# Folding a pointwise convolution into the 3x3 weights on the chip, with its bias as border products

### Which function is being tuned?

```python
x = x + splat(group_norm(x))            # stage 1: products with a 21x21 Gaussian per pixel, clipped to 0..1
t = haar_subbands(group_norm(x))        # stage 2: [4, 128, 48, 48], subbands transposed
t = conv2d(t, dw_w, dw_b, groups=128, pad=1)   # depthwise 3x3
t = conv2d(t, pw_w, pw_b, pad=0)               # pointwise, 128 -> 128
t = conv2d(t, cv_w, cv_b, pad=1)               # full 3x3, 128 -> 128, zero padding of the pointwise result
x = x + inverse_haar(gelu(t))           # exact gelu
```

### What does the change do?

The pointwise weights are multiplied into the nine 3x3 tap matrices on the chip (`merge`), in f32, inside the last splat tile. The depthwise result is then split in f16 halves directly from SBUF, the first by ScalarE and the second by VectorE, and the convolution reads those. Padding applies to the pointwise result, whose bias therefore contributes less at the borders: the bias is added whole (`offsets`), and small products of `beta` with a mask take away the taps that fall outside. TensorE now runs all five groups of an image one after the other.

```diff
+VS = 128.0
+BR = 41
...
+def border_table():
+    table = np.zeros((P, 3 * PATCH + 1), np.float32)
+    for t in range(TAPS):
+        outside = np.zeros((3, PATCH), bool)
+        for k, row in enumerate((0, 1, PATCH - 1)):
+            for col in range(PATCH):
+                r, c = row + t // 3 - 1, col + t % 3 - 1
+                outside[k, col] = not (0 <= r < PATCH and 0 <= c < PATCH)
+        for p in (t, 32 + t):
+            table[p, :3 * PATCH] = -VS * outside.reshape(-1)
+            table[p, 3 * PATCH] = VS
+    return table
...
-        W_BANKS = [[8, 9], [0, 1, 2, 3], [4, 5, 6, 7]]
+        W_BANKS = [[0, 1, 2, 3], [4, 5, 6, 7], [8]]
+        MERGE_WEIGHTS = (3, 11)
+        SUM_OFFSETS = (3, CH - 1)
...
             def sums(t, h0, h1):                       # GpSimd
                 pool.wait_ge(x1_done, 2 * (t + 1))
+                if t == 2:
+                    pool.wait_ge(merged, len(W_BANKS))
...
-            def pointwise_hi(b):                       # ScalarE
+            def depthwise_hi(b):
+                if b == 1:
+                    act.wait_ge(splat_done, TILES * NG)
+                if b >= 2:
+                    act.wait_ge(cv_done, NG * (b - 1))
                 for g, (r0, r1) in enumerate(GROUPS):
-                    act.wait_ge(pw_done, n + 1)
-                    act.activation(u[:, b % 2, 0, r0:r1, :], bank_pw[g]..., ACT.Identity, bias=ubias)
+                    if g < NG - 1:
+                        act.wait_ge(dw_done, (NG - 1) * b + g + 1)
+                    else:
+                        act.wait_ge(dw_pool, b + 1)
+                    act.activation(u[b % 2][0][:, r0:r1], depth(b)[:, r0:r1], ACT.Copy).then_inc(u_hi_done, 1)
...
             for m, taps in enumerate(W_BANKS):
                 act.wait_ge(wtr_done, m + 1)
+                n = len(taps) * P
+                act.activation(cvt[:, taps[0] * P:taps[0] * P + n], bank_tr[m][:, 0:n], ACT.Copy).then_inc(cvt_done, 1)
+            clip_low(3, 1)
+            for m, taps in enumerate(W_BANKS):
+                act.wait_ge(merged, m + 1)
+                n = len(taps)
+                if m == len(W_BANKS) - 1:
+                    act.activation(beta[:, :], bank_tr[m][0:BR, BETA_AT:BETA_AT + P], ACT.Copy).then_inc(beta_hi, 1)
+                act.activation(cv_t[:, 0, taps[0]:taps[0] + n, :]..., bank_tr[m][:, 0:n * P], ACT.Copy).then_inc(w_hi_done, 1)
...
+            def merge():                               # TensorE
+                for m, taps in enumerate(W_BANKS):
+                    pe.wait_ge(cvt_done, m + 1)
+                    n = len(taps) * P
+                    last = pe.matmul(bank_tr[m][:, 0:n], pwc[:, 0:P], cvt[:, taps[0] * P:taps[0] * P + n],
+                                     start=True, stop=True)
+                    if m < len(W_BANKS) - 1:
+                        last.then_inc(merged, 1)
+                for t in range(TAPS):
+                    last = pe.matmul(bank_tr[-1][0:BR, BETA_AT:BETA_AT + P], ubt[:, TAPS - 1 - t:TAPS - 1 - t + BR],
+                                     cvt[:, P * t:P * (t + 1)], start=(t == 0), stop=(t == TAPS - 1))
+                last.then_inc(merged, 1)
+            def sum_offsets():
+                pe.wait_ge(mask_done, 1)
+                pe.wait_ge(w_lo_done, len(W_BANKS))
+                pe.wait_ge(beta_done, 1)
+                pe.matmul(bank_tr[-1][:, OFFSET_AT:OFFSET_AT + 1], beta[:, :], mask[:, 3 * PATCH:MASK_W],
+                          start=True, stop=True).then_inc(offset_sum, 1)
...
-            def pointwise(q, b2):
...
+            def border(o, g):
+                r0, r1 = GROUPS[g]
+                rows = [(r0 == 0, 0, 0), (r1 == PATCH, r1 - r0 - 1, 2)]
+                for there, row, k in rows:
+                    if there:
+                        pe.matmul(o[:, row, :], beta[:, :], mask[:, k * PATCH:(k + 1) * PATCH],
+                                  start=False, stop=False, skip_group_check=True)
+                h0, h1 = (1 if r0 == 0 else 0), r1 - r0 - (1 if r1 == PATCH else 0)
+                sides = mask[:, PATCH:2 * PATCH:PATCH - 1].unsqueeze(1).to_broadcast([BR, h1 - h0, 2])
+                pe.matmul(o[:, h0:h1, 0:PATCH:PATCH - 1], beta[:, :], sides,
+                          start=False, stop=False, skip_group_check=True)
...
             def convolve(q, b2, groups):
                 for g in groups:
-                    pe.wait_ge(u_lo_done, NG + PB * NG * q + NG * b2 + min(g + 2, NG))
+                    pe.wait_ge(u_lo_done, PB * NG * q + NG * b2 + min(g + 2, NG))
...
+                        if t == TAP_ORDER[0]:
+                            border(o, g)
...
-            pe.wait_ge(w_hi_done, len(W_BANKS))
+            pe.wait_ge(cbias_done, 1)
             with pe.Fori(0, PAIRS) as q:
-                pointwise(q, 0)
-                convolve(q, 0, range(NG - 1))
-                pointwise(q, 1)
-                convolve(q, 0, range(NG - 1, NG))
-                convolve(q, 1, range(NG))
+                for b2 in range(PB):
+                    convolve(q, b2, range(NG))
...
             def depthwise_scale():                     # VectorE
                 largest(sd, dwc[:, :], AX.X).then_inc(sd_out, 1)
+                dve.wait_ge(sd_out, 1)
+                link(dve.reciprocal(ro, sd))
+                link(dve.tensor_scalar(dwc[:, :], dwc[:, :], ro, VS, ALU.mult, ALU.mult))
+                dve.memset(ubt[:, :], 0.0)
...
             def weights_lo():
...
+                dve.wait_ge(beta_hi, 1)
+                dve.tensor_tensor(beta[32:BR, :], bank_tr[-1][32:BR, BETA_AT:BETA_AT + P], beta[32:BR, :],
+                                  ALU.subtract).then_inc(beta_done, 1)
+            def offsets():
+                dve.wait_ge(offset_sum, 1)
+                dve.scalar_tensor_tensor(cbias, bank_tr[-1][:, OFFSET_AT:OFFSET_AT + 1], cscale, cvb[:, :],
+                                         ALU.mult, ALU.add).then_inc(cbias_done, 1)
...
-            def pointwise_lo(b):
+            def depthwise_lo(b):
+                if b == 0:
+                    dve.wait_ge(splat_done, (TILES - 1) * NG + 1)
                 for g, (r0, r1) in enumerate(GROUPS):
+                    dve.wait_ge(u_hi_done, NG * b + g + 1)
+                    dve.tensor_tensor(u[b % 2][1][:, r0:r1], depth(b)[:, r0:r1], u[b % 2][0][:, r0:r1],
+                                      ALU.subtract).then_inc(u_lo_done, 1)
...
             residual(2, 1)
-            pointwise_lo(0)
+            depthwise_lo(0)
+            offsets()
             residual(3, 0)
```

More of the change, by code:

```diff
@@ L41 @@
 WS = 256.0
-US = 0.25
+VS = 128.0
+BR = 41
 def shift(i):
@@ L97, in constants @@
     parts += [(-2.0 / PIX * (k == 0)).astype(np.float32)[:, None], np.full((P, 1), -0.5, np.float32)]
-    parts += [inverse.reshape(P, P)]
+    parts += [inverse.reshape(P, P), border_table()]
     return np.ascontiguousarray(np.concatenate(parts, axis=1))
+MASK_W = 3 * PATCH + 1
 CONST_W = P + NA * (3 * NRW + 1) + NJ * (3 * NCW + 1) + 2
@@ L127, in splat_wavelet_kernel @@
         product = sb("product", [P, PATCH - GROUPS[-1][0], PATCH])
-        cvw = sb("cvw", [P, P, TAPS])
+        u0_hi = sb("u0_hi", [P, SP], F16)
         pwc = sb("pwc", [P, P + 1])
@@ L131, in splat_wavelet_kernel @@
         cvb = sb("cvb", [P, 1])
-        pw_t = sb("pw_t", [P, P])
+        ubt = sb("ubt", [P, BR + TAPS - 1])
+        mask = sb("mask", [BR, MASK_W], F16)
+        beta = sb("beta", [BR, P], F16)
         cv_t = sb("cv_t", [P, 2, TAPS, P], F16)
@@ L145, in splat_wavelet_kernel @@
         (gauss, inv2, opn, bn1, mv1, gn1, mom, gmom, rmom, gn2, sd, so, ro, s2, r2,
-         ubias, cscale, omax, omx, romx, espl, first_sum, first_negm) = view(
+         cbias, cscale, omax, omx, romx, espl, first_sum, first_negm) = view(
             [3 * CH, 2 * CH, CH, 72, 4, 16, PAIRS * MOM, B * 2 * MOM, PB * MOM, 12 * PAIRS] + 13 * [1])
@@ L155, in splat_wavelet_kernel @@
         xt = xt_u[:, :].bitcast(F16).rearrange("p (s t k m) -> p s t k m", s=2, t=2, k=CH)
-        u = xt_u[:, :].bitcast(F16).rearrange("p (b s h w) -> p b s h w", b=2, s=2, h=PATCH)
         xh = [xh_t[:, 4 * PAD * PAD * t:4 * PAD * PAD * t + 4 * SP].bitcast(F32)
@@ L159, in splat_wavelet_kernel @@
         tpad = xh_t[:, :].bitcast(F32).rearrange("p (b h w) -> p b h w", b=2, h=PAD)
+        cvw = u0_hi[:, :].bitcast(F32).rearrange("p (c t) -> p c t", t=TAPS)
+        cvt = hp[:, 0, :]
+        mask32 = product[0:BR, :, :].rearrange("p h w -> p (h w)")[:, 0:MASK_W]
         RING = 8
@@ L173, in splat_wavelet_kernel @@
         late = kt[:, :, :].rearrange("p s n -> p (s n)")
-        acc = [acc0[:, :], late[:, 0:2 * SP].bitcast(F32)]
-        y = [late[:, 2 * SP * (1 + n):2 * SP * (2 + n)].bitcast(F32) for n in range(2)]
-        yp = [late[:, 2 * SP * (3 + n):2 * SP * (4 + n)].bitcast(F32) for n in range(2)]
+        acc1, y0, y1, yp0, yp1 = (late[:, SP + 2 * SP * n:SP + 2 * SP * (n + 1)].bitcast(F32) for n in range(5))
```

(95 more changed lines are left out.)

### Where does the old version spend its time?

How to read it: one execution, slowest core, us unless ns; L and a number is a source line. 1 busy time by engine, 2 the same in 40 slices (tenths; PEclk the granted TensorE clock), 3 DMA queues, 4 the chain that set the end, 5 groups by cost and what they waited for, 6 DMA issues and landing times.

```text
span 297.7 us, 3546 instructions
## 1 busy us (share of the span) xinstructions
PE 225.7 (76%) x1337; PEld 138.0 (46%) x1337; DVE 235.8 (79%) x245; ACT 108.0 (36%) x168; POOL 200.4 (67%) x129
## 2 busy tenths in 40 slices
PE   0004768699979999769991869997636999499993
PEld 0004556578868888524440335444202444254451
DVE  1896999999699489996999963299808999972664
ACT  1606845333966463237911210621024124001210
POOL 0859966631800589999999994299999999932300
PEclk9999959799999999979997579999766999789999
DMA  7996000000050700000066004998101013269876
GB/s 198 233 211 153 0 2 1 0 2 9 3 167 6 160 2 2 0 0 1 0 104 180 0 0 83 244 198 172 28 0 40 0 40 79 58 160 219 215 191 149
DMA packets 12850, 24.64 MB, mean 83 GB/s; under 512 B 6546, under 2 KB 7588, under 8 KB 11684
## 3 DMA queue, kind: packets, MB, share of 16 engines
q1 hardware_dynamic: 9572, 19.53, 29.4%
q10 hardware_dynamic: 3264, 4.93, 7.3%
HBM read 6.11 MB, written 4.72 MB: 36 GB/s over the span
## 4 chain that ended last, share of the span: by engine, by line
POOL 44%; DVE 18%; PE 17%; DMA 6%; issue 6%; ACT 5%; SPq 3%; DVEq 0%; POOLq 0%; ACTq 0%
POOL product L531 17%; PE bank L914 11%; POOL kt L532 10%; POOL acc L532 9%; DMA ht<-hp 4%; PE bank L854 4%; DMA x_sb<-in_x_dram 2%; DVE hp L979 2%; DVE kt L985 2%; ACT cst L661 2%; DVE xt_u L993 2%; DVE ht L979 2%; DVE x_sb L1004 1%; SPq L399 1%; ACT acc L686 1%
## 5 line engine op out<-in xcount | busy, mean ns | idle before, releaser
L914 PE MATMUL bank<-xt_u,cv_t 128*128 128x470 f16 (+5 forms) x540 | 109.6, 368 | 4.2 <-DVE xt_u L1093 4.2
L854 PE MATMUL bank<-kt,xt_u 128*128 128x280 f16 (+14 forms) x648 | 77.7, 281 | 8.4 <-DVE kt L985 8.4
L914 PEld LDWEIGHTS bank<-xt_u,cv_t 128*128 128x128 f16 x540 | 54.5, 101 | 60.9 <-issue 7.2
L854 PEld LDWEIGHTS bank<-kt,xt_u 128*128 128x128 f16 x648 | 60.8, 101 | 22.9 <-POOL kt L495 8.6
L1072 DVE SCALAR_TENSOR_TENSOR acc<-xh_t,dwc,acc 128x1920 f32<-128x1920 f32 (+3 forms) x24 | 45.9, 1940 | 15.2 <-ACT acc L686 14.7
L531 POOL TENSOR_SCALAR product<-xh_t,dwc 128x384 f32<-128x384 f32 x32 | 48.9, 1528 | 6.6 <-ACT acc L686 3.8
L1072 DVE SCALAR_TENSOR_TENSOR kt<-xh_t,dwc,kt 128x1920 f32<-128x1920 f32 (+3 forms) x24 | 49.8, 2102 | 0.5
L706 ACT ACTIVATE kt<-bank,cvb,small 128x480 f32<-128x480 f32 (+1 forms) x20 | 14.7, 733 | 67.0 <-PE bank L914 67.0
L532 POOL TENSOR_TENSOR kt<-kt,product 128x384 f32<-128x384 f32 x16 | 29.3, 1829 | 1.3
L532 POOL TENSOR_TENSOR acc<-acc,product 128x384 f32<-128x384 f32 x16 | 28.4, 1774 | 1.3
L1093 DVE SCALAR_TENSOR_TENSOR xt_u<-bank,small,xt_u 128x480 f16<-128x480 f32 (+1 forms) x20 | 12.6, 687 | 14.2 <-ACT xt_u L695 14.2
(11 more groups left out here) (118 smaller groups left out, 265.9 us busy)
## 6 DMA issues: line engine op xcount, KB each, us to landing
ht<-hp SPq DMA_DIRECT2D x16, 288.0 KB, 5.5
kt<-kt ACTq DMA_DIRECT2D x12, 288.0 KB, 4.5
r_sb<-x_sb SPq DMA_DIRECT2D x12, 288.0 KB, 7.0
out_dram<-r_sb SPq DMA_DIRECT2D x12, 288.0 KB, 4.9
x_sb<-in_x_dram SPq DMA_DIRECT2D x8, 288.0 KB, 7.7
x_sb<-in_x_dram SPq DMA_DIRECT2D x4, 576.0 KB, 16.2
cvw<-in_L_conv_cv_w_dram SPq DMA_DIRECT2D x1, 576.0 KB, 18.7
x_sb<-x_sb SPq DMA_DIRECT2D x2, 288.0 KB, 4.8
```

Source lines behind the costliest of these rows:

```text
L854: last = pe.matmul(o[:, lo - r0:hi - r0, c0:c1], xt[:, xs, t % 2, n, :], src[:, lo - ROWS[a][0]:hi - ROWS[a][0], :], start=(first and (xs, ...
L914: last = pe.matmul(o[:, h0 - r0:h1 - r0, c0:c1], cv_t[:, ws, t, :], u[:, b2, us, h0 + dr:h1 + dr, c0 + dc:c1 + dc], start=(t == TAP_ORDER[ ...
```

### How long did it take before?

| what | value |
|---|---|
| time, median of 3 runs | 298.8 us (298.62 to 299.98) |
| the profiled execution's own time, its span | 299.46 us, 297.7 us |
| busy share of TensorE, VectorE, ScalarE, GpSimd | 76%, 79%, 36%, 67% |
| convolution, L914, 540 matmuls | 109.6 us |
| pointwise, L897, 40 matmuls | 25.7 us |
| VectorE depthwise taps, L1072, 48 instructions | 95.7 us |
| f16 half on ScalarE, L695, 20 instructions | 12.2 us, mean 643 ns |
| f16 rest on VectorE, L1093, 20 instructions | 12.6 us, mean 687 ns |
| granted clock of TensorE over the span | 0.919 |

### What was predicted before the run?

Depthwise sums on VectorE and GpSimd pace the kernel, TensorE the tail. The convolution ends at 285.0 us instead of 290.88, 5.9 us off; VectorE's small steps add 0.3, net 5.6: 293.2 us, range 290.3 to 296.5.

### What happened to the run time?

New time over old: 1.0442, so slower.

The changed kernel takes 310.32 us, the median of 10 runs (308.88 to 311.81), against 297.84 us for the kernel before in the same comparison. The ratio is 1.0442, with a 95% interval of 1.040 to 1.0484: slower by 12.5 us. The forecast was 293.2 us. The profiled execution has a span of 308.6 us.

A forecast was written before the change was run, and what follows sets the result against it.

The forecast's parts named there:

- gain of 5.6 us: Whole kernel: the last convolution ends 5.9 us sooner, VectorE's small steps add 0.3 us; net 5.6 us, chance of faster 0.87.
- the price of the halves: VectorE before the last convolution: copies of about 0.6 us each, so it starts near 258 + 1.1 us, less earlier savings.
- the result step ahead of the last subtractions: VectorE, image 3: the first result step ends at 257.98 us as before, and the halves are made after it.
- TensorE's order: TensorE's tail: image 2 finishes its five groups early, leaving five groups, 27.2 us, instead of six groups, 32.42 us.
- GpSimd's strip no longer gates the last convolution: Image 3: its convolution waits only for the halves of its first two groups, starting at 256.9 us.
- the merge is off the path: Last splat tile: the weight merge adds about 4 us to TensorE, where the depthwise sums are taken to be the later path.
- VectorE's small early steps: VectorE: the change's few small steps add 0.3 us to the time.
- 2.2 us were to come off where the pointwise step is gone: Ahead of the last convolution: 1.3 us comes off at image 1 and about 0.9 us at image 2.
- the two halves ahead of the last convolution: Image 3, after the first result step: the halves of its first two groups take 1.1 us.
- border products: Last convolution on TensorE: seven border products take 0.9 us, a guess.
- The price of 201 ns a product: Last convolution on TensorE: five groups at 201 ns a matmul take 27.2 us.
- a slow clock in the exposed tail: Last convolution: clock about 0.7 instead of 0.9 makes 27 us 35; with late merge about 301 us; chance of slower 0.06.

### Why was the prediction wrong?

**What the loss is.** The changed kernel took 310.32 us against 297.84 before; the forecast was a gain of 5.6 us, to 293.2. The subtraction that makes the second f16 half used to read one operand from PSUM and now reads both from SBUF, and then it takes turns with GpSimd, whole instruction by whole instruction. Its twenty instances went from 12.6 to 29.8 us. With its operand put back in PSUM and all else of the change kept, the kernel took 297.56 us; with only that operand moved to SBUF in the old kernel it took 307.43 us, with 298.12 for the old kernel beside it. Holding GpSimd back until the last five subtractions were made, with both operands in SBUF, brought 304.7 us: the five took 2.82 us instead of 7.65, and the result step ahead of them 3.31 instead of 5.72.

**How the turns look.** In the changed kernel GpSimd starts an addition at 227.98 us that runs 2.61 us; VectorE's first subtraction of image 2 starts at 228.58 and takes 2.53 us, 2.0 up to the addition's end and about 0.5 of its own. The Trainium skill, "SBUF — State Buffer", section "SBUF: two separate sides", says that a VectorE instruction with two SBUF inputs and a GpSimd instruction that reads SBUF exclude each other for the whole instruction. The traces agree: the fastest instance takes 0.54 us and the slowest 3.09, and with one input in PSUM all twenty take 0.60 to 0.72.

**The step that failed: the price of the halves.** The forecast put the new subtraction at about 0.6 us, the duration of the old one; it took 1.49 us on average. The operand's place was the change, and the price was taken from the old place. The trace of the kernel before had the warning. The same GpSimd product took 0.58 us beside VectorE's old subtractions, and 2.37 us beside its depthwise taps, which have two SBUF inputs:

```profile
226.22 0.58 POOL L531 TENSOR_SCALAR product<-xh_t,dwc 128x384 f32<-128x384 f32 x1
...
231.31 2.37 POOL L531 TENSOR_SCALAR product<-xh_t,dwc 128x384 f32<-128x384 f32 x1
```

The forecast also took the result step ahead of the last subtractions at its old duration, 3.61 us; in the changed kernel it took 5.72.

**Where the 12 us arise.** Set beside the run with the operand in PSUM, the changed kernel starts the depthwise sums of image 1 5.6 us late, behind the subtractions of image 0 (149.4 us against 143.8), and these sums give 2.6 us back (24.1 us against 26.7). It finishes the subtractions of image 1 at 183.1 instead of 176.7 us and starts the sums of image 2 3.8 us late; after the subtractions of image 2 it is 6.5 us late (234.4 against 227.9); after the first result step, which also takes turns with GpSimd, 8.3 (266.9 against 258.6); and at the start of the last convolution 13.0 (272.96 against 259.96). The end, 301.7 against 290.2 us, is 11.6 us late, since the convolution itself ran 1.4 us quicker behind the later start.

**Right: TensorE's order, and that GpSimd's strip no longer gates the last convolution.** The forecast let image 2 finish its five groups early and image 3 wait for the halves of its first two groups alone. Image 2 is finished at 260.7 us, and the last convolution waits only for two subtractions behind the first result step.

**Right: the merge is off the path.** Multiplying the pointwise weights into the 3x3 weights takes TensorE 4.2 us (120.57 to 124.77), forecast 4. Without it the kernel took 311.05 us, no less than with it.

**Too large: the gain of 5.6 us even without the turn-taking.** With the operand in PSUM the time was 297.56 us, not 293.2, and the last convolution ended at 290.19 us, 4.9 us behind the forecast's 285.3 (285.0 and 0.3 for VectorE's small steps). Four terms were off, and together they make 4.8 us.

First, VectorE's small early steps were put at 0.3 us and took 1.0: the statistics behind them start at 62.04 us instead of 60.96. GpSimd's first strip ended 1.8 us late (136.3 against 134.5 us), 1.5 more than forecast. On the way GpSimd's one-column scaling met VectorE's residual and took 1.14 us instead of 0.20, its additions began 2.0 us late (77.94 against 75.93), and two row sums of VectorE beside them took 2.60 and 2.55 us instead of 2.44 and 0.65. TensorE's granted clock was 0.72 instead of 1.00 from 84 to 90 us, but it is not the reason: with GpSimd held back at the end, and with the merge left out, the same two sums were as slow, the clock was 1.00, and the strip still ended at 136.3 and 136.1 us. This is read from the traces; no run takes the early steps out.

Second, 2.2 us were to come off where the pointwise step is gone, 1.3 at image 1 and 0.9 at image 2. At image 1 they did (1.1 us from the end of GpSimd's strip to the next subband sums, instead of 2.5). At image 2 nothing came off: the subtractions took 3.12 us in both kernels, as they already overlapped with ScalarE's halves.

Third, the two halves ahead of the last convolution took 1.4 us (258.58 to 259.96) instead of 1.1.

Fourth, the last convolution took 30.2 us instead of 28.1. Its border products cost 0.7 us by their pieces in the chain (0.15 + 0.03 + 4 x 0.12 + 0.02), against a guess of 0.9. The price of 201 ns a product was the mean of six groups, two of them the short last group of an image; the last convolution has one short group in five. At the durations under a clock of 1.00 (5.58 us for 27 long products, 3.83 for 24 short ones) its 135 products would take 26.6 us and the 162 of the kernel before 30.9, so the different mix is worth about 0.8 us; this is an estimate. The 135 took 29.5 us, 2.9 more than that, and the 162 took 32.42, 1.5 more. That is the clock, granted at 0.50 (the lower level, 1.2 GHz) from 260 to 265 us behind the idle time, and at 1.00 from 270. In the kernel before the same slow start (0.51 from 258 to 263 us) fell on the last group of image 2, which the new order had moved away.

**The named risk, a slow clock in the exposed tail, was not the cause.** The forecast feared a granted clock of 0.7 over the whole last convolution, 8 us. In the changed kernel its first five microseconds had 0.68 and the rest 1.00; by the same estimate that cost 1.5 us, as much as in the kernel before.

### What carries over to other kernels?

When a change moves an operand of VectorE from PSUM to SBUF, price the instruction anew: if it then has two SBUF inputs, look at what GpSimd does beside it, and count up to one GpSimd instruction of waiting for each of VectorE's. Short instructions pay most for their length, since a 0.55 us subtraction can wait 2.5 us for a long addition. Work put off TensorE is only a gain if the engine that paces the stage does not pay for it.

### What did the runs show of the hardware that was not expected?

A tiny GpSimd step pays as well: scaling one column took 0.20 us in the kernel before and 1.15 us in the changed one, where it met VectorE's residual at 76.5 us. With the operand in PSUM, a shift of 1.0 us in VectorE's early steps put GpSimd's next additions 2.0 us late, and 1.8 us were left 58 us further down.

And idle time of TensorE ahead of an exposed convolution is paid a second time, though not by its length: behind 12.3 us of it in the changed kernel the next five microseconds had a granted clock of 0.68, behind 3.66 us with the operand in PSUM 0.50, and behind 4.1 us with GpSimd held back 0.50. By the estimate above the low clock cost 1.5, 2.9 and 2.6 us.
